# Folding four heads' weighted shares with products of TensorE instead of adding them per head on VectorE, in a graph attention layer

**Profile.** How to read it: one execution, slowest core, us unless ns; L and a number is a source line. 1 busy time by engine, 2 the same in 40 slices (tenths; PEclk the granted TensorE clock), 3 DMA queues, 4 the chain that set the end, 5 groups by cost and what they waited for, 6 DMA issues and landing times. The chain is left out here.

```text
span 2280.3 us, 50408 instructions
## 1 busy us (share of the span) xinstructions
PE 2244.7 (98%) x19968; PEld 1766.3 (77%) x19968; DVE 1863.3 (82%) x3776; ACT 1923.8 (84%) x2724; POOL 1009.8 (44%) x592
## 2 busy tenths in 40 slices
PE   8999999999999999999999999999999999899997
PEld 4688888888888888888888888888888888667665
DVE  4788888988888888888888988888898888645544
ACT  4499999999999999999999999999999999822221
POOL 6175555555555555555555555555555551000000
PEclk9999999999999999999999999999999999999999
DMA  9632222222222222276222222222222220301110
GB/s 310 225 116 83 86 83 85 78 83 82 80 86 84 82 82 87 78 181 171 87 87 87 87 87 87 87 84 88 82 80 84 82 82 27 98 21 53 56 38 19
DMA packets 152279, 208.80 MB, mean 92 GB/s; under 512 B 16880, under 2 KB 77296, under 8 KB 151280
## 3 DMA queue, kind: packets, MB, share of 16 engines
q1 hardware_dynamic: 151120, 201.39, 29.7%
q0 software_dynamic: 928, 4.19, 0.5%
HBM read 178.26 MB, written 23.07 MB: 88 GB/s over the span
## 5 line engine op out<-in xcount | busy, mean ns | idle before, releaser
L118 POOL TENSOR_SCALAR mask<-adj_part 128x512 bf16<-128x512 int32 x504 | 967.5, 1925 | 877.9 <-DMA adj_part<-in_adj 679.9
L784 DVE CUSTOM_DVE_ANT_0 exps<-score_ps,mask 128x1024 f32<-128x1024 f32 x1024 | 1220.8, 1220 | 39.9 <-PE score_ps L643 26.9
L757 ACT ACTIVATE exps<-exps,neg_max 128x2048 f32<-128x2048 f32 x512 | 1020.4, 1997 | 3.3 <-DVE neg_max L795 3.3
L679 PEld LDWEIGHTS turn_ps<-ident,exps 128*128 128x128 f32 x8192 | 917.5, 140 | 54.4 <-ACT exps L757 2.3
L679 PE MATMUL turn_ps<-ident,exps 128*128 128x128 f32 x8192 | 956.8, 272 | 2.8 <-ACT turned_sb L745 2.5
L745 ACT ACTIVATE turned_sb<-turn_ps 128x512 f32<-128x512 f32 x1536 | 830.8, 597 | 77.5 <-PE turn_ps L679 65.9
L643 PE MATMUL score_ps<-k_stack,q_stack 128*128 128x512 f32 x2048 | 611.1, 420 | 1.5 <-DVE part_max L784 1.5
L695 PE MATMUL turn_ps<-turned_sb,v_sb 128*32 128x256 f32 x8192 | 468.6, 381 | 0.0
L643 PEld LDWEIGHTS score_ps<-k_stack,q_stack 128*128 128x128 f32 x2048 | 336.7, 189 | 117.0 <-issue 53.4
L695 PEld LDWEIGHTS turn_ps<-turned_sb,v_sb 128*32 128x32 f32 x8192 | 253.1, 110 | 175.3 <-issue 21.1
L807 DVE COPY turned_sb<-turn_ps 128x512 f32<-128x512 f32 x512 | 351.2, 686 | 7.5 <-PE turn_ps L679 7.5
(11 more groups left out here) (57 smaller groups left out, 666.8 us busy)
## 6 DMA issues: line engine op xcount, KB each, us to landing
adj_part<-in_adj SPq DMA_DIRECT2D x496, 256.0 KB, 2.8
q_stack<-q_halves SPq DMA_DIRECT2D x256, 64.0 KB, 2.3
q_halves<-turned_sb SPq DMA_DIRECT2D x16, 512.0 KB, 4.7
k_stack<-k_halves SPq DMA_DIRECT2D x16, 512.0 KB, 8.5
exps<-in_x_T SPq DMA_DIRECT2D x8, 512.0 KB, 11.7
k_stack<-exps SPq DMA_DIRECT2D x32, 128.0 KB, 6.2
k_halves<-turned_sb SPq DMA_DIRECT2D x8, 512.0 KB, 5.3
ctx_rows<-ctx_rows_sb SPq DMA_DIRECT2D x64, 64.0 KB, 2.5
```

Of the source, the lines that this page charges most:

```text
L118: nc.gpsimd.tensor_scalar(mask[buf][:, c * CONV:(c + 1) * CONV], adj_part[c % 2][:, :], 0.0, MASKED, ALU.is_equal, ALU.mult).then_inc(adj_ ...
L679: last = nc.tensor.transpose(bank_of(v, FILLS * k + f)[:, j * P:(j + 1) * P], part[:, kt * P:(kt + 1) * P], ident[:, :])
L757: nc.scalar.activation(exps[s][:, cols], exps[s][:, cols], ACT.Exp, bias=neg_max[:, b, s:s + 1], scale=1.0, accum_out=half_sums[:, b, half ...
L784: nc.vector.tensor_tensor_reduce(out=exps[s][:, part_of(u, k)], in0=score_ps[s][:, :], in1=mask[u // GROUP % 2 * PAIRED + s][:, k * WIDE:( ...
```

**Timings so far.**

| | before |
|---|---|
| time, median of 3 runs | 2281.05 us (2280.06 to 2284.98) |
| the profiled execution: its time, its span | 2282.16 us, 2280.3 us |
| TensorE matmuls (PE) | 2244.7 us busy, 98% |
| TensorE weight loads (PEld) | 1766.3 us busy, 77% |
| VectorE (DVE) | 1863.3 us busy, 82% |
| ScalarE (ACT) | 1923.8 us busy, 84% |
| GpSimd (POOL) | 1009.8 us busy, 44% |
| granted clock of TensorE, mean | 0.996 |

**Task.**

```python
# N = 2048 nodes in the source; the arrays used here have N = 4096, D_MODEL = 256, 8 heads of 32, D_FF = 1024
mask = adj.astype(jnp.float32) + jnp.eye(n, dtype=jnp.float32)
q = (h @ Wq.T + bq).reshape(n, N_HEADS, D_K)
k = (h @ Wk.T + bk).reshape(n, N_HEADS, D_K)
v = (h @ Wv.T + bv).reshape(n, N_HEADS, D_K)
scores = jnp.einsum('nhd,mhd->hnm', q, k) / jnp.sqrt(jnp.float32(D_K))
scores = jnp.where(mask[None, :, :] == 0, jnp.float32(-1000000000.0), scores)
attn = jax.nn.softmax(scores, axis=-1)
ctx = jnp.einsum('hnm,mhd->nhd', attn, v).reshape(n, D_MODEL)
attn_out = ctx @ Wo.T + bo
h1 = _layer_norm(h + attn_out, ln1_g, ln1_b)
ff = jax.nn.relu(h1 @ W1.T + b1) @ W2.T + b2
h2 = _layer_norm(h1 + ff, ln2_g, ln2_b)
```

**Patch.** The shares of each unit are copied to a slot of their own among four. Every fourth step, ahead of its weighing run, four products with a matrix of four stacked 32 x 32 identities (fold_ones) as weights add the four shares of each of the four heads; head h lands on partitions 32h to 32h+31 of the bank of fill 16. VectorE copies that bank to SBUF (folded_sb), the next step turns it with two transposes, and VectorE multiplies the turned rows with the inverse sums straight out of the bank. The two transposes and the addition of every step are gone, inv_sum has two buffers, bias_v shares the memory of ctx_cols, and the loops run one step longer.

```diff
-            inv_sum = sb("inv_sum", [P, PAIRED, GROUP])
-            ctx_cols = sb("ctx_cols", [P, PAIRED * P])
+            inv_sum = sb("inv_sum", [P, 2, PAIRED, GROUP])
+            ctx_cols = sb("ctx_cols", [P, GROUP, PAIRED * P])
+            folded_sb = sb("folded_sb", [P, PAIRED * P])
+            fold_ones = sb("fold_ones", [P, DK])
...
-            bias_v = sb("bias_v", [P, 2, D])
+            bias_v = ctx_cols[:, 0:2, :]
...
-                    elif before + FILLS_OF_STEP == SUMS_FILL and v > 1:
-                        pe.wait_ge(summed, v - 1)
+                    elif before + FILLS_OF_STEP == SUMS_FILL:
+                        pair, step = divmod(v - 1, GROUP)
+                        if step == 0 and pair > 0:
+                            pe.wait_ge(fold_copied, pair)
+                        elif step == 1 and pair > 0:
+                            pe.wait_ge(normed, pair)
...
-                def turn_sums(v):
-
-                    if not there(v - 1):
+                def fold(v):
+
+                    if v == 0 or v % GROUP != 0:
                         return
                     wait_for_bank(v, SUMS_FILL)
                     pe.wait_ge(ctx_copied, v)
+                    if v == GROUP:
+                        pe.wait_ge(fold_ones_ready, 1)
+                    for h in range(GROUP):
+                        last = nc.tensor.matmul(bank_of(v, SUMS_FILL)[h * DK:(h + 1) * DK, 0:PAIRED * P],
+                                                fold_ones[:, :], ctx_cols[:, h, :],
+                                                start=True, stop=True, tile_position=(0, h * DK))
+                    last.then_inc(folded, 1)
+
+                def turn_folded(v):
+                    if v < GROUP or v % GROUP != 1:
+                        return
+                    wait_for_bank(v, SUMS_FILL)
+                    pe.wait_ge(fold_copied, v // GROUP)
                     for s in range(PAIRED):
                         last = nc.tensor.transpose(bank_of(v, SUMS_FILL)[:, s * P:(s + 1) * P],
-                                                   ctx_cols[:, s * P:(s + 1) * P], ident[:, :])
+                                                   folded_sb[:, s * P:(s + 1) * P], ident[:, :])
                     last.then_inc(ctx_turned, 1)
...
-                for v in range(UNITS + 1):
+                for v in range(UNITS + 2):
...
-                    turn_sums(v)
+                    turn_folded(v)
+                    fold(v)
                     weigh(v)
...
-                    nc.vector.tensor_copy(ctx_cols[:, :], bank_of(v, WEIGHED_FILL)[:, 0:PAIRED * P]).then_inc(ctx_copied, 1)
-
-                def add_tiles(v):
-
-                    if not there(v):
-                        return
-                    dve.wait_ge(ctx_turned, v + 1)
-                    pair, head = divmod(v, GROUP)
-                    if pair > 1 and head == 0:
+                    nc.vector.tensor_copy(ctx_cols[:, v % GROUP, :], bank_of(v, WEIGHED_FILL)[:, 0:PAIRED * P]
+                                          ).then_inc(ctx_copied, 1)
+
+                def copy_folded(v):
+
+                    if v < GROUP or v % GROUP != 0:
+                        return
+                    dve.wait_ge(folded, v // GROUP)
+                    if v > GROUP:
+                        dve.wait_ge(ctx_turned, v // GROUP - 1)
+                    nc.vector.tensor_copy(folded_sb[:, :], bank_of(v, SUMS_FILL)[:, 0:PAIRED * P]).then_inc(fold_copied, 1)
+
+                def normalize(v):
+
+                    if v < GROUP or v % GROUP != 1:
+                        return
+                    pair = v // GROUP - 1
+                    dve.wait_ge(ctx_turned, pair + 1)
+                    dve.wait_ge(inv_ready, GROUP * (pair + 1))
+                    if pair > 1:
                         dve.wait_ge(ctx_stored[pair % 2], 16 * PAIRED * (pair // 2))
-                    nc.vector.tensor_reduce(ctx_rows[pair % 2][:, :, head, :],
-                                            bank_of(v + 1, SUMS_FILL)[:, 0:PAIRED * P].rearrange(
-                                                "p (s j d) -> p s d j", s=PAIRED, j=SUB),
-                                            AX.X, ALU.add).then_inc(summed, 1)
-
-                def normalize(v):
-
-                    if not there(v) or v % GROUP != GROUP - 1:
-                        return
-                    dve.wait_ge(summed, v + 1)
-                    dve.wait_ge(inv_ready, v + 1)
-                    rows = ctx_rows[v // GROUP % 2]
-                    nc.vector.tensor_tensor(rows[:, :, :, :], rows[:, :, :, :],
-                                            inv_sum[:, :, :].unsqueeze(3).to_broadcast([P, PAIRED, GROUP, DK]),
-                                            ALU.mult).then_inc(normed, 1)
+                    nc.vector.tensor_tensor(ctx_rows[pair % 2][:, :, :, :],
+                                            bank_of(v, SUMS_FILL)[:, 0:PAIRED * P].rearrange(
+                                                "p (s h d) -> p s h d", s=PAIRED, h=GROUP),
+                                            inv_sum[:, pair % 2, :, :].unsqueeze(3).to_broadcast(
+                                                [P, PAIRED, GROUP, DK]), ALU.mult).then_inc(normed, 1)
...
-                for v in range(UNITS + 2):
+                dve.wait_ge(ident_ready, 1)
+                nc.vector.tensor_reduce(fold_ones[:, :], ident[:, :].rearrange("p (j d) -> p d j", j=SUB),
+                                        AX.X, ALU.add).then_inc(fold_ones_ready, 1)
+                for v in range(UNITS + 3):
                     mask_scores(v + 1, 0, 1)
-                    add_tiles(v - 2)
-                    normalize(v - 2)
+                    copy_folded(v - 1)
+                    normalize(v - 1)
                     add_sums(v - 1)
                     copy_ctx(v - 1)
                     mask_scores(v + 1, 1, 0)
```

More of the change, by code:

```diff
@@ L173, in build_gnn_layer @@
             ctx_copied = sem("ctx_copied")
+            fold_ones_ready = sem("fold_ones_ready")
+            folded = sem("folded")
+            fold_copied = sem("fold_copied")
             ctx_turned = sem("ctx_turned_b")
-            summed = sem("summed")
             sum_found = sem("sum_found")
@@ L821, in invert_sums @@
                     dve.wait_ge(sum_found, v + 1)
-                    nc.vector.reciprocal(inv_sum[:, :, v % GROUP], row_sum[:, :]).then_inc(inv_ready, 1)
+                    nc.vector.reciprocal(inv_sum[:, v // GROUP % 2, :, v % GROUP], row_sum[:, :]).then_inc(inv_ready, 1)
                 def copy_ctx(v):
```

**Outcome.** About level: a run takes 0.22% less time than it did.

| | before | after |
|---|---|---|
| time, median of 20 runs each | 2282.82 us (2280.06 to 2285.93) | 2277.79 us (2274.33 to 2282.42) |
| the profiled execution: its time, its span | 2282.16 us, 2280.3 us | 2276.98 us, 2275.2 us |
| VectorE busy | 1863.3 us | 1828.0 us |

The ratio is 0.9978, 95% interval 0.9971 to 0.9985: faster by 5 us, where 20 us were forecast, and outside the range that was given.

A forecast was written before the change was run, and what follows sets the result against it. TensorE was taken to bound the attention stage: 39.7 us of transposes removed, less 9.9 us kept and 7.3 us of folds, nets 22.5 us. With about 1 us of tail and 1 to 2 us of waits: 2261 us, range 2255 to 2271.

The forecast's parts named there:

- The direction: Whole kernel: forecast to become faster, with chances of 0.91 faster, 0.06 within 0.2% and 0.03 slower.
- the path: Attention stage: TensorE sets the pace, and the shares' transposes stand in line between scoring and weighing; net 22.5 us off.
- what the transposes of the shares cost: Between scoring and weighing: 0.31 us a step, 39.7 us removed over 128 steps, 9.9 us given back for 32 pairs.
- what a fold costs: Ahead of every fourth weighing run: four fold products take 0.23 us, 7.3 us for 32 folds.
- the tail: End of the kernel: a copy and a fold in series add about 1 us.
- VectorE's saved work: VectorE loses three additions in four, but idles 135 us ahead of copying the shares, so worth nothing.
- other engines hold nothing back: Attention steps: waits involving ScalarE and VectorE were to lose 1 to 2 us of the gain.
- The way of ending slower: Fold products do not overlap, with 0.3 us drain each side: 1.5 us a fold, 49 us, about 2300 us; slower: chance 0.03.
- its rival: The same slower case at the folds: no overlap and 0.3 us drain each side, about 2300 us; slower: chance 0.03.

**Why the prediction was wrong.**

The direction and the path were right, and the size was not: 22.5 us of TensorE's time were to go, and about 5 us went (2282.82 to 2277.79 us). The main cause is that the cut was priced too high twice on TensorE itself: part of the time ahead of weighing is the price of changing from 128x128 to 128x32 products, which stays when the transposes go, and the fold takes twice the instructions counted. Nothing that the runs show was lost to waits on other engines. A step is one unit of the attention stage, and four make a group. In each group 0.70 us was foretold and 0.14 to 0.15 us came (steps of 14.74 to 14.76 us before; 14.77, 14.56, 14.56 and 14.97 us after). Of the missing 0.55 us, 0.3 us is the change of shape and 0.21 us the fold; the rest is as small as the differences between steps of one kind. That a gain was left at all owes something to luck: the two errors took some 17 of the 22.5 us.

**Wrong: what the transposes of the shares cost.** The prediction took the 0.31 us from the first transpose to the first weighing product as wholly theirs. It holds two things: two transposes at 0.109 us each, 0.22 us, and 0.09 us for the change to the 128x32 products of weighing. Without the transposes the change comes right behind the scores, and costs 0.10 us there: weighing starts 1.10 us after the last scores, where the transposes had started 1.00 us after them. A plain step is therefore 0.20 us shorter, not 0.31. Three steps of four pay this, the fold step too, since its products are 128x32 as well: 96 x 0.10 = 10 us. Two runs show it. The kernel before without the transposes took 28.6 us less, 0.22 us a step, not the 39.7 us that 0.31 us would give. And the same transposes, moved into the middle of the weighing run, made the kernel 36.5 us slower (2319.09 against 2282.56 us), 0.285 us a step for one more change each way and no more work. The Trainium skill, page "TensorEngine Tiling (Array Packing)", section "Tiling Modes", says: "Changing tiling mode (not just tile) drains the TensorE". By that rule a price falls due at each change between 128x128 and 128x32 products, whatever they compute, and the traces agree: 0.09 to 0.10 us on the way in, and 0.29 us for a way out and back. It isn't a matter of transposing or of the kind of product: ordinary fp32 128x128 products in the middle of weighing began as late as the transposes did, 1.86 us after the start of a half run that takes 1.73 us at its spacing.

**Wrong: what a fold costs.** The prediction read 64 weighing products in 3.66 us and gave four fold products 4/64 of it. The row counts instructions, and an fp32 product of this kind is two: the code has 8 x 4 = 32 products in a weighing run, not the 64 that the description of the kernel before names too. A fold is eight instructions, 0.46 us from its start to that of weighing. With the four fold products left out, the fold step fell from 14.97 to 14.53 us, so 0.44 us net, and the time by 11.6 us (7.5 to 15.8); 32 x (0.44 - 0.23) = 7 us. The step with the fold is 0.2 us longer than before the change, which takes back what one of the two plain steps wins.

**The sum with both put right.** Over four steps: -0.20 twice, 0 for the step that keeps its transposes, +0.22 to 0.24 for the fold step (0.44 for the fold less the 0.20 of a plain step, or 14.97 against 14.75) gives -0.16 to -0.18 us; times 32 is 5.1 to 5.8 us. Less the tail of 0.7 us this is 4.4 to 5.1 us, and the measured difference is 5.0 us, with 3.4 to 6.6 us by the interval.

**Right: the tail.** One copy and one fold in series were given 1 us. From the last copy of shares to the last store it is 2.59 us (1984.79 to 1987.38) where it was 1.87 (1990.67 to 1992.54): 0.7 us.

**Right: VectorE's saved work is worth nothing.** It is busy 35 us less, and waits more for the shares, 203.5 us over the whole run in place of 173.8.

**Nearly right: other engines hold nothing back.** I had set aside 1 to 2 us. The deeper cut of the run without the transposes came through in full, 0.20 us in each step of the trace. The profile of the kernel after does put 18.2 us of idle weight loads down to ScalarE's copy. Halving that copy (0.39 us for 0.60) left the time at 0.9976 of before against 0.9978, and weighing at 1.11 us behind the scores. That row names a copy that ended at the fitting moment, not what TensorE waited for.

**The way of ending slower** was that fold products would not overlap and that 0.3 us would be lost on each side of them, at 1.5 us a fold. They did overlap: eight instructions in a row took 0.44 us. The 0.3 us on each side rested on no row; the price of a change exists, but it is 0.09 to 0.10 us on the way in and about 0.2 us on the way out, and the fold adds none, as it stands ahead of products of its own shape. The prediction so had such a price in its rival and at nothing in its own sum, where it belonged.

**What stays open.** Whether another pair of sizes costs the same was not measured, and no run tells what TensorE does in the 0.09 to 0.10 us.

**What to carry to other kernels.**

Between the start of a small piece of TensorE's work and the start of the next lies its own time and that of the change to the next shape of weights; taking the piece out takes out only the first. Price a piece by the spacing of the same instruction in a long run (here 0.109 us a transpose), put the price of each change between full-array and column-tiled products in a term of its own, and count how many changes the new order has. Before scaling a row, hold its count against the loops of the code: here a product was two instructions.

**What the runs showed of the hardware.**

- Going from 128x128 to 128x32 products costs 0.09 us behind transposes and 0.10 us behind scores. One more way out and back costs 0.29 us, of which 0.09 us is the way back. In the kernel before, the weight load of the transposes behind the scores starts 0.23 us ahead of their matmul. Across the change the loads do not run ahead: they start with the first matmul of the new size, after 0.17 to 0.41 us idle.
- An fp32 product with 128x32 weights and 256 columns is two instructions, and eight of them over four column groups take 0.46 us to the start of weighing. Leaving them out shortens the step by 0.44 us, where eight within the weighing run take 0.43 us, so they pass about as densely as there.
- A releaser in the profile can be a coincidence. With the copy halved, part of the same idle stretches, up to 0.37 us long, went from ScalarE's copy to "issue", and no time moved.
